# A background part of the attention groups, issued ahead of the group's outputs

## The chip, the cores and the metric

The kernel runs on one core of a Trainium2 chip. The metric is the device time of one execution in microseconds (us).

## The reference

One block of a vision transformer over 8 images of 224 x 224 pixels, all in float32. Each image becomes 3136 patches of 48 numbers and two class rows, so N = 3138 rows of C = 128.

```python
h = concat(cls_tok, cls, patches @ W.T + b)                   # (8, 3138, 128)
x = layernorm(h)
q, k, v = heads(x @ Wqkv.T + bqkv)                            # 8 heads of 16
q, k = rope(q), rope(k)
a = softmax(q @ k.T * 16 ** -0.5) @ v
h = h + (merge(a) @ Wproj.T + bproj)
y = layernorm(h)
s = softmax(mean(y, rows) @ Wg + bg); e = argmax(s)           # one expert of 16 per image
h = h + s[e] * (y @ We[e] + be[e])
```

## The kernel before

**Attention.** The main work is 8 images x 8 heads of attention over 3138 x 3138 scores. The keys lie in 25 tiles of at most 128 rows; each tile is taken against two halves of the queries (1570 columns each), which gives 50 strips a head. The strips are laid end to end and cut into 78 units of 1008 columns. For a unit TensorE computes scores into one of three PSUM buffers S (`qk`, line 1035): two matmuls of 504 columns or their pieces, one on the rows 0 to 49 of the array and one on rows 64 to 113. ScalarE takes exp of the unit (line 621) into one of six slots of the ring E. When all units of a strip are there, TensorE multiplies them with the values (`pv`, line 1058): 128 rows, four column tiles of 32, accumulated over 25 strips in a bank PO[half]. The outputs of a half are copied out by VectorE (`copy_out`, line 861, counted by `o_out`) and stored.

**Groups.** Three units make a group; a head has 26, numbered 0 to 25. In group i TensorE issues the scores of the three units of the next group (in group 25 those of the next head's first units), and then the outputs of the strips that are complete, `GROUP_STRIPS[i]`: two strips, in groups 8 and 22 one. Each score waits for the exponential that frees its buffer, three units back (`probs`). The outputs of group 13 (`SECOND`) start the second half.

**Background.** The rest of the block is cut into pieces and these into parts of one or two matmuls, and the tables `A_AT` and `C_AT` put at most one part into a group. The A pieces prepare the next image: embed (line 952, 51 rows of the array), turn (a transpose, line 955), value (line 957), query and key (line 964). The C pieces finish the image before: project (line 987), turn (line 990), route (line 972), gate (lines 976 and 977), expert (line 992). An image has 91 A parts and 65 C parts. They write the bank PO that the outputs of this half don't use: bank 1 in groups 1 to 12, bank 0 from group 14. A parts are issued for the first seven turns of the image loop, C parts for the last seven. The first part of a piece waits (`background`, lines 1095 to 1112) until the bank's outputs are copied out and until VectorE has drained the piece before it (`a_drained`, `c_drained`). VectorE drains a piece with one operation (lines 707, 717, 732, 746, 822, 832, 854) and then works on what it read. Heads 0, 5 and 6 have parts up to group 25, which there is the last part of a piece.

**Ends of a half.** `background_over(1)` in group 13, ahead of the outputs, and `background_over(0)` at the end of a head hold TensorE until the last piece in that bank is drained, since the next outputs write it.

**Other waits around it.** ScalarE's exponential waits for its scores, and for each third unit also for the strips that read the slot of E which it overwrites (`used`). The DMA queue is SP's alone; it waits for drained pieces and is paced by the count of scores. The shift of the scores by row maxima (`maxima`, `MAXIMA_AT`) is in the program, but its lines 1000 to 1015 have no instructions in the trace.

Of the kernel before, what the change touches and what calls it, by code (L numbers as in the profile page):

```python
# [117 lines left out]
MAXIMA_AT = (5, 0)  # L118
# [3 lines left out]
def bank_of(group):  # L122

    return 1 if group < SECOND else 0


def pieces_in(at, bank):

    return sorted({i for group, (i, part) in at.items() if bank_of(group) == bank})
# [44 lines left out]
def wait_apart(engine, sem, count, passed):  # L174


    engine.wait_ge(sem, count)
    engine.sem_inc(passed, 1)
# [6 lines left out]
def vit_tower(nc, io, out):  # L185
# [11 lines left out]
    def following(b, k=1):  # L197

        return nc.s_assert_within(b + k, k, B - 1, skip_runtime_bounds_check_because="the If around it sees to it")
# [5 lines left out]
    with ctx:  # L205
# [725 lines left out]
        def _(pe):  # L931
# [5 lines left out]
            def before_piece(a, i, bank, part):  # L937

                kind, g = A_PIECES[i]
                if part == 0:  # L940
                    if kind == "embed" and g == 0:
                        pe.wait_ge(pixels_in, 32 * a + 32)
                    elif kind == "turn":
                        pe.wait_ge(xn_ready, NG * a + g + 1)
                    elif kind == "value":

                        pe.wait_ge(a_drained, NA * a + NG + g + 1)
                if kind in ("embed", "turn", "value"):
                    for t in tiles(kind, g, part):
                        r, at = rows_of(t), (t % 4) * C  # L950
                        if kind == "embed":
                            last = nc.tensor.matmul(bank[0:r, at:at + C], XS[:, t * P:t * P + r], WE[:],  # L952
                                                    start=True, stop=True)
                        elif kind == "turn":
                            last = nc.tensor.transpose(bank[:, at:at + r], XN[0:r, t, :], ident[0:r, 0:r])  # L955
                        else:
                            last = nc.tensor.matmul(bank[0:r, at:at + C], XNT[:, t * P:t * P + r], WV[:],  # L957
                                                    start=True, stop=True)
                else:
                    side = A_KINDS.index(kind) - 3  # L960
                    s, w = CHUNKS[g]
                    w0 = w // 4 * 2
                    x, y = (0, w0) if part == 0 else (w0, w)
                    last = nc.tensor.matmul(bank[:, x:y], WQK[:, side, :], XNT[:, s + x:s + y], start=True, stop=True)  # L964
                if part == parts_of(kind, g) - 1:
                    last.then_inc(a_issued, 1)

            def after_piece(turn, i, bank, part):
                kind, g = C_PIECES[i]
                if kind == "route":  # L970
                    pe.wait_ge(routed, 4 * turn + 1)
                    last = nc.tensor.matmul(bank[0:1, 0:EXPERTS], mean[:], WG[:], start=True, stop=True)
                elif kind == "gate":
                    pe.wait_ge(routed, 4 * turn + 4)
                    pe.wait_ge(expert_in, 32 * turn + 32)
                    nc.tensor.matmul(bank[:, 0:1], ones[:], gate[:], start=True, stop=True)
                    last = nc.tensor.matmul(bank[:, 4:4 + C], ones[:], BS[:], start=True, stop=True)
                else:
                    if part == 0:
                        if kind == "project" and g == 0:  # L980
                            pe.wait_ge(attn_ready, turn + 1)
                        elif kind == "turn":
                            pe.wait_ge(xn2_ready, NG * turn + g + 1)
                    for t in tiles(kind, g, part):
                        r, at = rows_of(t), (t % 4) * C
                        if kind == "project":
                            last = nc.tensor.matmul(bank[0:r, at:at + C], NUM[:, t * P:t * P + r], WP[:],  # L987
                                                    start=True, stop=True)
                        elif kind == "turn":
                            last = nc.tensor.transpose(bank[:, at:at + r], XN[0:r, t, :], ident[0:r, 0:r])  # L990
                        else:
                            last = nc.tensor.matmul(bank[0:r, at:at + C], XNT[:, t * P:t * P + r], WS[:],  # L992
                                                    start=True, stop=True)
                if part == parts_of(kind, g) - 1:
                    last.then_inc(c_issued, 1)
# [90 lines left out]
            with pe.Fori(0, B) as b:  # L1086
                for h in range(HEADS):
                    a_at, c_at = A_AT.get(h, {}), C_AT.get(h, {})

                    def background(i):  # L1090

                        bank = bank_of(i)
                        if i in c_at:
                            piece, part = c_at[i]
                            with pe.If(b > 0):
                                if part == 0:

                                    pe.wait_ge(o_out[bank], HEADS * b + h + 1 - bank + 1)
                                    if piece:
                                        pe.wait_ge(c_drained, NCP * b + piece)  # L1100
                                after_piece(b, piece, PO[bank], part)
                        if i in a_at:
                            piece, part = a_at[i]
                            with pe.If(b < B - 1):
                                if part == 0:

                                    pe.wait_ge(o_out[bank], HEADS * b + h + 1 - bank + 1)
                                    if piece:
                                        pe.wait_ge(a_drained, NA * following(b) + piece)
                                    if pieces_in(c_at, bank):  # L1110
                                        pe.wait_ge(c_drained, NCP * b + pieces_in(c_at, bank)[-1] + 1)
                                before_piece(following(b), piece, PO[bank], part)

                    def background_over(i):

                        a_last, c_last = pieces_in(a_at, i)[-1:], pieces_in(c_at, i)[-1:]
                        if a_last:
                            with pe.If(b < B - 1):
                                wait_apart(pe, a_drained, NA * following(b) + a_last[0] + 1, passed)
                        if c_last:  # L1120
                            with pe.If(b > 0):
                                wait_apart(pe, c_drained, NCP * b + c_last[0] + 1, passed)

                    for i in range(GPH):
                        if i < GPH - 1:
                            for u in range(SLOTS * i + SLOTS, SLOTS * i + 2 * SLOTS):
                                qk(b, h, u)
                        elif h < HEADS - 1:
                            for u in range(SLOTS):
                                qk(b, h + 1, u)  # L1130
                        else:
                            with pe.If(b < B - 1):
                                for u in range(SLOTS):
                                    qk(following(b), 0, u)
                        if i == SECOND:
                            background_over(1)
                        for k in GROUP_STRIPS[i]:
                            pv(b, h, k)
                        if (h, i) == MAXIMA_AT:
                            with pe.If(b + (1 - needed) * B < B - 1):  # L1140
                                wait_apart(pe, o_out[1], HEADS * b + h + 1, passed)
                                maxima(following(b))
                        background(i)
                    background_over(0)
            for i in range(NCP):

# [58 lines left out]
```

## Time and profile before

| | |
|---|---|
| runs | 5007.18, 5010.64, 5011.85 us; median 5010.64 |
| profiled execution | 5005.1 us |
| its span | 5003.3 us |
| TensorE, matmuls | 4700.4 us busy, 94% |
| TensorE, weight loads | 2303.2 us, 46% |
| ScalarE | 4615.3 us, 92% |
| VectorE | 1180.1 us, 24% |
| GpSimd | 61.4 us, 1% |
| mean granted clock of TensorE | 0.98 |

The span runs from the first to the last instruction of the profiled execution; the device time has a little around it. Matmuls are pipelined and their ends are modelled, so TensorE's busy share is not its share of peak. An average over the span mixes groups with a part and groups without one.

### The profile page before, as it was taken

What the parts mean: (1) busy time and instruction counts of PE and PEld (TensorE: products, weight loads), DVE (VectorE), ACT (ScalarE), POOL (GpSimd) and SP (SyncE); (2) the same over time, 40 slices, a digit from 0 to 9 for tenths busy, and PEclk for the clock granted to TensorE, in tenths of its full rate; (3) what the DMA queues carried; (4) which work ended last, traced back from release to release, by engine and by line L of the source; (5) the groups of instructions that cost most, each with busy time, mean ns of one, the idle gap of its engine ahead of it and who ended that gap; (6) DMA issues with size and microseconds to landing.
All of it is one profiled execution on the core that took longest, in us unless ns stands there. A gap on an engine that the chain in (4) does not pass through costs nothing.

```text
span 5003.3 us, 120613 instructions
## 1 busy us (share of the span) xinstructions
PE 4700.4 (94%) x42756; PEld 2303.2 (46%) x42756; DVE 1180.1 (24%) x2985; ACT 4615.3 (92%) x5018; POOL 61.4 (1%) x76
## 2 busy tenths in 40 slices
PE   3899999999999999999999999999999999999994
PEld 3444444444444444444444444444444444444442
DVE  7113102332023310234111430124202332000114
ACT  0899999999999999999999999999999999999992
POOL 0000000000000000000000000000000000000000
PEclk7999999999999999999999999999999999999996
DMA  4323331431333332442333332342331441333212
GB/s 140 61 64 81 67 49 42 109 94 33 64 64 102 80 54 41 91 101 53 66 53 94 86 65 46 65 102 75 60 62 42 118 86 28 64 57 76 35 30 69
DMA packets 133232, 346.37 MB, mean 69 GB/s; under 512 B 22093, under 2 KB 94232, under 8 KB 119320
## 3 DMA queue, kind: packets, MB, share of 16 engines
q1 hardware_dynamic: 132656, 338.44, 32.2%
q8 instruction: 393, 6.44, 0.6%
q14 instruction: 183, 1.50, 0.1%
HBM read 219.67 MB, written 118.68 MB: 68 GB/s over the span
## 4 chain that ended last, share of the span: by engine, by line
PE 72%; ACT 18%; issue 5%; DVE 3%; DMA 1%; ACTq 1%; SPq 0%; DVEq 0%
PE PO L1058 35%; PE S L1035 28%; ACT E L621 18%; PE PO L964 2%; PE PO L987 2%; PE PO L957 1%; PE PO L992 1%; PE PO L952 1%; PE PO L955 1%; PE PO L990 1%; ACTq L619 0%; DVE QB L746 0%; DVE XN L690 0%; DVE PARTS L761 0%; DVE QSH L755 0%
## 5 line engine op out<-in xcount | busy, mean ns | idle before, releaser
L621 ACT ACTIVATE E<-S 128x1008 f32<-128x1008 f32 x4992 | 4608.9, 1032 | 282.2 <-PE S L1035 249.7
L1058 PE MATMUL PO<-E,VX 128*32 128x393 f32 (+4 forms) x27136 | 2485.2, 484 | 12.8 <-issue 10.1
L1035 PE MATMUL S<-QA,KA 50*128 50x504 f32 (+27 forms) x13120 | 1961.0, 388 | 151.6 <-ACT E L621 80.6
L1035 PEld LDWEIGHTS S<-QA,KA 50*128 50x128 f32 x13120 | 1223.4, 183 | 897.5 <-ACT E L621 618.9
L1058 PEld LDWEIGHTS PO<-E,VX 128*32 128x32 f32 x27136 | 763.9, 108 | 1060.9 <-issue 468.0
L861 DVE COPY OB<-PO 128x393 f32<-128x393 f32 x128 | 72.3, 565 | 891.6 <-PE PO L1058 889.0
L964 PE MATMUL PO<-XNT,WQK 128*128 128x224 f32 x448 | 149.9, 425 | 31.4 <-DVE QB L746 30.8
L707 DVE COPY H<-PO 128x512 f32<-128x512 f32 (+1 forms) x56 | 35.5, 634 | 525.3 <-PE PO L952 524.9
L854 DVE SCALAR_TENSOR_TENSOR VRES<-PO,gcol,VRES 128x512 f32<-128x512 f32 (+1 forms) x56 | 38.6, 693 | 488.2 <-PE PO L992 487.9
L822 DVE TENSOR_TENSOR VRES<-PO,H 128x512 f32<-128x512 f32 (+1 forms) x56 | 35.4, 632 | 485.2 <-PE PO L987 485.1
L732 DVE TENSOR_TENSOR VRES<-PO,BV 128x512 f32<-128x512 f32 (+1 forms) x56 | 35.4, 634 | 481.0 <-PE PO L957 481.0
L964 PEld LDWEIGHTS PO<-XNT,WQK 128*128 128x128 f32 x448 | 73.3, 201 | 149.4 <-issue 109.2
L746 DVE TENSOR_SCALAR QB<-PO,BQK 128x448 f32<-128x448 f32 (+1 forms) x112 | 76.7, 684 | 265.1 <-PE PO L964 262.0
L987 PE MATMUL PO<-WP,XN 128*128 128x128 f32 (+1 forms) x400 | 93.8, 328 | 37.2 <-DVE XN L806 35.2
L987 PEld LDWEIGHTS PO<-WP,XN 128*128 128x128 f32 (+1 forms) x400 | 59.4, 194 | 125.6 <-issue 122.6
L596 POOL COPY VX<-VH 128x400 f32<-128x400 f32 x64 | 52.1, 815 | 4705.8 <-DMA VH<-v_scratch 3245.8
L952 PEld LDWEIGHTS PO<-WE,DX 51*128 51x128 f32 (+1 forms) x400 | 61.4, 200 | 96.5 <-issue 95.6
L992 PEld LDWEIGHTS PO<-WS,XNT 128*128 128x128 f32 (+1 forms) x400 | 58.6, 191 | 98.4 <-issue 95.5
L957 PEld LDWEIGHTS PO<-WV,XNT 128*128 128x128 f32 (+1 forms) x400 | 59.0, 192 | 94.2 <-issue 93.2
L952 PE MATMUL PO<-WE,DX 51*128 51x128 f32 (+1 forms) x400 | 95.6, 334 | 2.1 <-issue 2.1
L717 DVE COPY XNT<-PO 128x512 f32<-128x512 f32 (+1 forms) x56 | 35.0, 625 | 255.0 <-PE PO L955 255.0
L992 PE MATMUL PO<-WS,XNT 128*128 128x128 f32 (+1 forms) x400 | 93.1, 325 | 1.5 <-DVE VRES L854 1.5
(80 smaller groups left out, 1144.3 us busy)
## 6 DMA issues: line engine op xcount, KB each, us to landing
QA<-qk_scratch SPq DMA_DIRECT2D x384, 196.1 KB
KA<-qk_scratch SPq DMA_DIRECT2D x384, 196.1 KB
qk_scratch<-PARTS SPq DMA_DIRECT2D x96, 448.0 KB, 3.0
o_scratch<-OB SPq DMA_DIRECT2D x128, 196.5 KB, 2.0
v_scratch<-VRES SPq DMA_DIRECT2D x32, 400.0 KB, 2.7
VH<-v_scratch SPq DMA_DIRECT2D x64, 200.0 KB, 3.2
DX<-r_scratch SPq DMA_DIRECT2D x48, 196.5 KB
XN<-o_scratch SPq DMA_DIRECT2D x48, 196.5 KB
```

Of the source, the lines that this page charges most:

```text
L596: nc.gpsimd.tensor_copy(VX[par][:, :, 0:HD], VH[par][:]).then_inc(v_staged, 1)
L621: nc.scalar.activation(E[:, at:at + UW].rearrange("p (n w) -> p n w", w=BW), S[u % SLOTS][:, :, 0:BW], ACT.Exp, scale=SCALE).then_inc(prob ...
L746: nc.vector.tensor_scalar(QB[:, 0:w], bank[:, 0:w], BQK[:, side:side + 1], None, ALU.add).then_inc(a_drained, 1)
L861: nc.vector.tensor_copy(OB[:], PO[half][:, 0:JW]).then_inc(o_out[half], 1)
L952: last = nc.tensor.matmul(bank[0:r, at:at + C], XS[:, t * P:t * P + r], WE[:], start=True, stop=True)
L955: last = nc.tensor.transpose(bank[:, at:at + r], XN[0:r, t, :], ident[0:r, 0:r])
L957: last = nc.tensor.matmul(bank[0:r, at:at + C], XNT[:, t * P:t * P + r], WV[:], start=True, stop=True)
L964: last = nc.tensor.matmul(bank[:, x:y], WQK[:, side, :], XNT[:, s + x:s + y], start=True, stop=True)
L987: last = nc.tensor.matmul(bank[0:r, at:at + C], NUM[:, t * P:t * P + r], WP[:], start=True, stop=True)
L992: last = nc.tensor.matmul(bank[0:r, at:at + C], XNT[:, t * P:t * P + r], WS[:], start=True, stop=True)
L1035: last = nc.tensor.matmul(S[u % SLOTS][0:r, n, at:at + w], KA[par][rows_, kt * P:kt * P + r].bitcast(F32R), QA[par][rows_, q0:q0 + w].bitc ...
L1058: last = nc.tensor.matmul(PO[half][32 * j:32 * j + 32, to:to + c1 - c0], VX[par][0:r, kt, :], E[0:r, c0 % EW:c0 % EW + c1 - c0], start=kt ...
```

## The change

The call of `background(i)` is moved from the end of a group to the place between its scores and its outputs, behind `background_over(1)` where there is one. In the group of `MAXIMA_AT` it is not called; no part is assigned to that group. Nothing else is changed: no part, no wait and no table.

```diff
                         if i == SECOND:
                             background_over(1)
+                        if (h, i) != MAXIMA_AT:
+                            background(i)
                         for k in GROUP_STRIPS[i]:
                             pv(b, h, k)
                         if (h, i) == MAXIMA_AT:
                             with pe.If(b + (1 - needed) * B < B - 1):
                                 wait_apart(pe, o_out[1], HEADS * b + h + 1, passed)
                                 maxima(following(b))
-                        background(i)
                     background_over(0)
```

## Rows read from the trace of the kernel before

**Rows 1.** The page's costliest groups: line, engine, operation; busy, mean ns; idle before.
```profile
L621 ACT ACTIVATE E<-S 128x1008 f32<-128x1008 f32 x4992 | 4608.9, 1032 | 282.2 <-PE S L1035 249.7
```

**Rows 2.** The chain that ended last, in head 2 of image 3: start, us, what.
```profile
2096.82 1.48 PE PO L1058 x16
2098.30 0.42 PE PO L957 x2
2098.71 1.02 PE S L1035 x6
```

**Rows 3.** Whom TensorE's matmuls waited for: us in total, times, longest.
```profile
PE S L1035 <- DVE VRES L854: 7.5, 7, 1.1
PE S L1035 <- DVE XNT L832: 7.1, 7, 1.0
PE S L1035 <- DVE H L707: 7.1, 7, 1.0
...
PE PO L1058 <- ACT E L621: 0.4, 1, 0.4
```

**Rows 4.** Timeline, end of head 0 of image 3: start, us, engine, operation [idle before].
```profile
2002.82 0.48 PE L952 MATMUL PO<-WE,DX 51*128 51x128 f32 x2
2003.35 0.69 DVE L707 COPY H<-PO 128x512 f32<-128x512 f32 x1 [9.43 <-PE PO L952]
...
2004.32 1.01 PE L1035 MATMUL S<-QA,KA 50*128 50x116 f32 x8 [1.01 <-DVE H L707]
...
2004.91 2.81 ACT L621 ACTIVATE E<-S 128x1008 f32<-128x1008 f32 x3 [1.32 <-PE S L1035]
...
2005.26 2.68 PE L1058 MATMUL PO<-E,VX 128*32 128x393 f32 x16
```

**Rows 5.** Timeline of ScalarE at the ends of heads 5 and 6.
```profile
2380.97 1.91 ACT L621 ACTIVATE E<-S 128x1008 f32<-128x1008 f32 x2 [1.27 <-PE S L1035]
...
2455.82 1.92 ACT L621 ACTIVATE E<-S 128x1008 f32<-128x1008 f32 x2 [1.33 <-PE S L1035]
```

**Rows 6.** Busy us by stretch (PE, PEld, DVE, ACT, POOL), granted clock, DMA.
```profile
803.90:807.20 3.30, 3.30 (x20) 1.64 (x24) 1.08 (x5) 2.45 (x3) 0.00 (x0) 0.51 0.17 63
...
4254.80:4258.10 3.30, 3.30 (x24) 1.43 (x16) 0.00 (x0) 2.43 (x4) 0.16 (x1) 0.51 1.03 245
```

**Rows 7.** Timeline of TensorE: embed parts, groups 2 and 12; value parts, same groups.
```profile
1938.94 0.37 PE L952 MATMUL PO<-WE,DX 51*128 51x128 f32 x1
1938.95 0.49 PE L1035 MATMUL S<-QA,KA 50*128 50x504 f32 x1
1939.15 0.27 PE L952 MATMUL PO<-WE,DX 51*128 51x128 f32 x1
1939.18 0.48 PE L1035 MATMUL S<-QA,KA 50*128 50x464 f32 x2
...
1966.63 0.37 PE L952 MATMUL PO<-WE,DX 51*128 51x128 f32 x1
...
2086.58 0.49 PE L957 MATMUL PO<-WV,XNT 128*128 128x128 f32 x2
...
2115.39 0.49 PE L957 MATMUL PO<-WV,XNT 128*128 128x128 f32 x2
```

**Rows 8.** Timeline around groups 8 and 9 of head 2, image 3.
```profile
2102.56 0.54 PE L1058 MATMUL PO<-E,VX 128*32 128x393 f32 x4
...
2104.97 0.51 PE L1035 MATMUL S<-QA,KA 50*128 50x504 f32 x3 [0.37 <-ACT E L621]
2105.41 0.54 PE L1058 MATMUL PO<-E,VX 128*32 128x393 f32 x4
...
2104.79 2.84 ACT L621 ACTIVATE E<-S 128x1008 f32<-128x1008 f32 x3
2107.82 1.91 ACT L621 ACTIVATE E<-S 128x1008 f32<-128x1008 f32 x2 [0.19 <-PE S L1035]
```

**Rows 9.** One branch of `background` on TensorE's queue: ns min/median/max.
```profile
L1104 PEldq COMPARE_BRANCH  x728: 67/68/360, 150.7 to 4679.7; - x182
```

## The prediction

> **What bounds the kernel now.** I read the page's engine shares first, then its costliest groups, the chain of waits in order of time, who waited for whom, and at last the timeline of a few stretches. ScalarE runs 4,992 exponentials [rows 1] and is 92% busy, TensorE 94%; neither view alone says which is the bound, so the stages have to be read. In a group with a part, the chain lies wholly on TensorE: outputs 1.48 us, the part 0.42, scores 1.02, then outputs again [rows 2], 2.9 us a group, where ScalarE needs 2.84 for its three exponentials and then idles 0.19 [rows 8]. So groups with a part are set by TensorE, groups without one by ScalarE.
>
> The list of waits says something that speaks against the obvious hope, that the part would fill a wait of the outputs. In the whole span TensorE's outputs waited for an exponential 0.4 us, once [rows 3]. There is nothing to fill there. But three rows beside it name a wait of TensorE at a score, for VectorE's copies of H, XNT and VRES: 7 times each, 21.7 us in all. These are the ends of heads 0, 5 and 6, whose last part is issued in group 25, right ahead of `background_over(0)`. The timeline of one such end [rows 4]: the part starts at 2002.82, VectorE copies it out at 2003.35 for 0.69 us, and the next score starts only at 2004.32, 1.50 us after the part began. ScalarE runs dry and is idle 1.32 us; at the other two ends 1.27 and 1.33 [rows 5].
>
> After such a stop the clock sometimes falls. The outputs that follow that stop take 2.68 us [rows 4] where 1.48 is usual [rows 2], and the granted clock in stretches of this kind is 0.51, that is 1.2 GHz for nearly all of it; TensorE had been idle 1.01 us before. Four of the 21 ends show this; the first and the last of the four are given [rows 6].
>
> **The change, part by part.** It adds no instruction, but turns the order scores, outputs, part into scores, part, outputs, in 156 parts of each of 7 turns (91 before-attention parts, 65 after-attention parts), 1,092 in all. The part's waits and its two branches move with it. No DMA is issued by the moved code, and SP's and POOL's queues are not passed; their waits on drained pieces are met about 1.5 us earlier.
>
> *The ends of heads 0, 5, 6.* The last part is now followed by the outputs of group 25, so the drain (1.50 us from the part's start [rows 4]) lies under the part itself, 0.42, and outputs, 1.48 [rows 2]: 1.90 us, 0.4 to spare. What is late next is only the ordinary idle after a group with a part, 0.19 us [rows 8]. Gain: 7 x (1.32 + 1.27 + 1.33) = 27.4 us, less 21 x 0.19 = 4.0, so 23.4 us. The slow clock after four of them goes too: 4 x (2.68 - 1.48) = 4.8 us. Sum 28.2 us. If the cover were gone, at most the stall of before would return.
>
> *Parts on all 128 rows (value, turn, query, key, project, expert).* The three phases still follow each other and each still changes operands once in a cycle. So the sum of a group, 1.48 + 0.42 + 1.02, stays. From the third score to the outputs 0.44 us pass (2104.97 to 2105.41 [rows 8]); no row shows a part behind a score. Bounds: nothing, if the change of operands from score to part costs what score to outputs does, and in each direction some hundredths of a us a part; I take nothing, since the part keeps both a score and outputs as neighbours.
>
> *Embed parts.* Here the neighbour matters. Embed uses 51 rows of the array, the scores 50 rows in either half. Today a score matmul starts at 1938.95, between the two passes of the part (1938.94 and 1939.15), and the first score of the part's own half starts at 1939.18, 0.24 us after the part [rows 7]: one half of the array scores while the other embeds. That is why an embed group takes (1966.63 - 1938.94) / 10 = 2.77 us and a value group (2115.39 - 2086.58) / 10 = 2.88 [rows 7]. After the change an embed part stands between the third score and outputs that need all rows. Bounds: nothing, if the part's weights load while the third score streams, so that it delays the outputs by the same 0.24 that it now delays the first score; above, the whole overlap is lost, 25 x 7 = 175 parts x 0.11 = 19 us. The row nearest is the 0.24, so I take a low value, 4 us.
>
> The Trainium skill, in "TensorE: Matmul & The Clock Gate", section "Part 3: Packing small matmuls — row/col tiling", says that a weight load overlaps matmuls in flight only when its row group differs, and that matmuls start and end in program order. By the first half embed, sharing rows with one score half, would have its load exposed, and the sum would come by the 19 instead of the 4. The second half does not agree with rows 7, where a later score starts between the two passes of an earlier part. These sentences price nothing here; the case is the first rival.
>
> *Waits that are passed earlier.* A piece's first part waits until the piece before it is drained, and the outputs now queue behind that wait, and behind them the next scores. Parts start where outputs start now, 2102.56 and 2105.41 in the tightest place, the one-strip group [rows 8]: 2.85 us apart against 1.50 for a drain. All parts of a run move alike, so VectorE's distances stay. I cost this at nothing; without the cover it would show as TensorE waiting at parts.
>
> *Outputs 0.4 us later in the group.* ScalarE's third exponential waits, in groups 9 to 12 and 22 to 25, for the group's first strip. In rows 8 that strip ends at about 2105.41 + 0.87 = 2106.28, plus 0.42 = 2106.70, against a third exponential at about 2104.79 + 2 x 0.9 = 2106.6: 0.1 late, and ScalarE has 0.19 us idle behind it. I take 1 us, between 0 and 5.
>
> *Branches.* A branch takes 68 ns, at most 360 [rows 9]. It now runs behind the third score, which covers 0.44 us [rows 8], instead of behind 1.5 us of outputs. I cost it at nothing; without the cover it is the slow rival.
>
> Sum: -28.2 + 4 + 1 = -23 us. The profiled execution took 5005.1 us, with 1.8 around its span, and lies 5.5 under the median 5010.64. On the median: 4987.
>
> **The rivals.**
> 1. *The overlap of embed is lost whole.* For it: an all-rows neighbour on one side, and the value groups' 2.88. Against it: the part's other neighbour is still a score in the same half. -28.2 + 19 + 1 = -8 us: 5002.
> 2. *Slower: the part's issue is no longer covered.* The place is the gap between third score and part in every moved part. If the branch is exposed at 68 ns: 1,092 x 0.068 = 74 us against the 23, so 5062. It decides from 23 / 1,092 = 0.021 us a part on, and is slower by over 10 us from 0.030. For it: TensorE is the bound there, so each 0.01 us shows. Against it: 0.44 us of score lies over it, and a branch of 68 ns leaves most of that over.
> 3. *The change does nothing.* The ends' stalls turn up elsewhere (the first groups of heads 1, 6, 7 wait for something else late, such as the copy-out), as the drains are due anyway. Against it: the same first groups run without a stop in the other heads. 5010.
>
> **How the numbers follow.** Forecast 0.57, rival 1 0.19, rival 2 0.15, rival 3 0.09. The forecast's own range, embed from 0 to 10 and the late outputs from 0 to 3, with 3 us either way on the stalls, is -31 to -12: 4979 to 4999. The range down to 4975 and up to 5010 takes in rivals 1 and 3 and leaves out rival 2. About 0.2%, 10 us, is what a measurement of this kernel can tell from no change. Faster by more: the forecast and a third of rival 1, 0.63. Within: the rest of it and rival 3, 0.22. Slower: 0.15.
>
> **What would show it.** Right: no wait of TensorE's scores for H, XNT or VRES; no gap of 1.3 us on ScalarE at the start of heads 1, 6, 7; no half clock there. Embed groups near 2.77 us, value groups at 2.88. Wrong: embed groups at 2.88 (rival 1); value and expert groups above 2.9 with TensorE idle between scores and part (rival 2); TensorE waiting at parts for VectorE. The half clock at the turn of the image is not touched and may shift by some us either way.

## The result and the profile after

The change takes 4986.92 us (median of 5 runs, 4985.07 to 4990.11) against 5010.64 (5 runs, 5007.18 to 5011.85): ratio 0.9955, 95% interval 0.9940 to 0.9969, that is 15 to 30 us less. The profiled execution is the slowest of the five (4990.11 us). Its span is 4988.3 us, 15.0 less than the one of before; why that is less than the medians say is told below (the turn of the image).

The costliest group on the page after answers to [rows 1]: ScalarE's idle time ahead of exponentials falls from 282.2 to 253.9 us.

```profile
L621 ACT ACTIVATE E<-S 128x1008 f32<-128x1008 f32 x4992 | 4623.1, 1030 | 253.9 <-PE S L1035 207.7
```

TensorE's waits after the change (us in total, times, longest). The three rows of [rows 3] in which scores wait for VectorE's copies of H, XNT and VRES are gone, and the outputs' one wait for an exponential is what it was.

```profile
PE S L1035 <- ACT E L621: 82.1, 225, 2.8
...
PE PO L1058 <- ACT E L621: 0.4, 1, 0.4
```

The timeline at the end of head 0 of image 3, to be laid beside [rows 4]: start, us, engine, operation.

```profile
1998.61 4.78 ACT L621 ACTIVATE E<-S 128x1008 f32<-128x1008 f32 x5
1998.93 1.24 PE L1035 MATMUL S<-QA,KA 50*128 50x504 f32 x7
2000.01 0.38 PE L952 MATMUL PO<-WE,DX 51*128 51x128 f32 x2
2000.32 1.53 PE L1058 MATMUL PO<-E,VX 128*32 128x393 f32 x16
2000.43 0.69 DVE L707 COPY H<-PO 128x512 f32<-128x512 f32 x1 [9.44 <-PE PO L952]
...
2001.78 1.10 PE L1035 MATMUL S<-QA,KA 50*128 50x116 f32 x8
```

The part stands at 2000.01, between scores and outputs. VectorE's copy runs from 2000.43 to 2001.12, wholly under the outputs (2000.32 to 1.53 us later), and the scores of the next head's group 0 follow at 2001.78 with no idle time noted before them. ScalarE has no gap in its five exponentials. Where [rows 5] have 1.27 and 1.33 us idle, at the ends of heads 5 and 6, ScalarE now runs on as well.

The chain in head 2 of image 3, the stretch of [rows 2]: nearly the same three lengths (scores vary by some hundredths of a us from group to group), with the part ahead of the outputs.

```profile
2082.13 1.46 PE PO L1058 x16
2083.58 1.11 PE S L1035 x7
2084.70 0.42 PE PO L957 x2
```

TensorE's timeline around embed parts (groups 2 and 12 of head 0) and value parts (the same groups of head 2), to be laid beside [rows 7].

```profile
1935.98 0.38 PE L952 MATMUL PO<-WE,DX 51*128 51x128 f32 x2
1936.30 0.52 PE L1058 MATMUL PO<-E,VX 128*32 128x393 f32 x1
...
1963.85 0.38 PE L952 MATMUL PO<-WE,DX 51*128 51x128 f32 x2
...
2081.64 0.49 PE L957 MATMUL PO<-WV,XNT 128*128 128x128 f32 x2
2082.06 0.54 PE L1058 MATMUL PO<-E,VX 128*32 128x393 f32 x4
...
2110.51 0.49 PE L957 MATMUL PO<-WV,XNT 128*128 128x128 f32 x2
```

Over these ten groups an embed group takes (1963.85 - 1935.98) / 10 = 2.79 us, before 2.77, and a value group (2110.51 - 2081.64) / 10 = 2.89, before 2.88. Over all embed parts of the two traces that follow one another by a group, the mean is 2.783 us both before and after; for value it is 2.878 and 2.876. From part to outputs pass 0.32 us for embed and 0.42 for value.

The busy time by stretch (us of PE, PEld, DVE, ACT, POOL, then granted clock, DMA): first the end of head 0 above, then the turn from image 2 to image 3.

```profile
1999.00:2003.00 4.00, 4.00 (x39) 2.20 (x41) 2.03 (x6) 3.96 (x5) 0.00 (x0) 1.00 0.02 4
...
1925.00:1932.50 7.50, 5.00 (x27) 2.28 (x29) 0.36 (x1) 5.05 (x6) 0.52 (x1) 0.57 0.50 114
```

The clock stays at 2.4 GHz over this end of a head (1.00), where [rows 6] have 0.51. At the turn of the image it is half for most of the stretch (0.57).

**Where the time went**, read off the starts of the 4,992 exponentials in the two profiled executions:

| stretch, summed over the images | before, us | after, us | difference |
|---|---|---|---|
| heads 1 and 7, first two groups, head 6, first group (7 images each) | 128.9 | 99.4 | -29.5 |
| head 0, groups 3 to 25 (7 images) | 447.2 | 447.6 | +0.4 |
| heads 2 to 5 (6 images) | 1804.1 | 1804.9 | +0.8 |
| head 0, groups 0 to 2 (8 images) | 78.2 | 91.2 | +13.0 |

### The profile page after: what moved, and what is told of

It is laid out like the page before. It is cut to its first block, busy times and chain, and to the rows that moved or that the text cites. A ratio compares the mean times of both kernels' runs of the same rounds, so it can differ in the third digit from the quotient of the medians.

```text
span 4988.3 us, 120613 instructions
## 1 busy us (share of the span) xinstructions
PE 4708.4 (94%) x42756; PEld 2367.7 (47%) x42756; DVE 1181.5 (24%) x2985; ACT 4629.5 (93%) x5018; POOL 60.4 (1%) x76
## 4 chain that ended last, share of the span: by engine, by line
PE 73%; ACT 17%; issue 5%; DVE 3%; DMA 1%; ACTq 1%; SPq 0%; DVEq 0%
PE PO L1058 35%; PE S L1035 29%; ACT E L621 17%; PE PO L964 2%; PE PO L987 2%; PE PO L957 1%; PE PO L992 1%; PE PO L952 1%; PE PO L955 1%; PE PO L990 1%; DVE QB L746 0%; ACTq L619 0%; DVE PARTS L761 0%; DVE QSH L755 0%; DVE QB L756 0%
## 5 line engine op out<-in xcount | busy, mean ns | idle before, releaser
L621 ACT ACTIVATE E<-S 128x1008 f32<-128x1008 f32 x4992 | 4623.1, 1030 | 253.9 <-PE S L1035 207.7
L1035 PE MATMUL S<-QA,KA 50*128 50x504 f32 (+30 forms) x13120 | 1939.0, 390 | 132.3 <-ACT E L621 82.1
L1035 PEld LDWEIGHTS S<-QA,KA 50*128 50x128 f32 x13120 | 1209.2, 184 | 1310.4 <-ACT E L621 1074.2
L1058 PEld LDWEIGHTS PO<-E,VX 128*32 128x32 f32 x27136 | 800.5, 109 | 978.8 <-issue 541.4
L717 DVE COPY XNT<-PO 128x512 f32<-128x512 f32 (+1 forms) x56 | 35.0, 626 | 245.7 <-PE PO L955 245.7
L957 PE MATMUL PO<-WV,XNT 128*128 128x128 f32 (+1 forms) x400 | 92.7, 324 | 0.0
L952 PE MATMUL PO<-WE,DX 51*128 51x128 f32 (+1 forms) x400 | 80.1, 295 | 1.9 <-issue 1.9
L832 DVE COPY XNT<-PO 128x512 f32<-128x512 f32 (+1 forms) x56 | 35.0, 625 | 192.7 <-PE PO L990 192.7
```

The lines of the kernel that those rows point to most:

```text
L621: nc.scalar.activation(E[:, at:at + UW].rearrange("p (n w) -> p n w", w=BW), S[u % SLOTS][:, :, 0:BW], ACT.Exp, scale=SCALE).then_inc(prob ...
L1035: last = nc.tensor.matmul(S[u % SLOTS][0:r, n, at:at + w], KA[par][rows_, kt * P:kt * P + r].bitcast(F32R), QA[par][rows_, q0:q0 + w].bitc ...
L1058: last = nc.tensor.matmul(PO[half][32 * j:32 * j + 32, to:to + c1 - c0], VX[par][0:r, kt, :], E[0:r, c0 % EW:c0 % EW + c1 - c0], start=kt ...
```

## The experiments

Times are medians; each is compared with runs of the kernel before on the same chip, whose medians were 5009.25 to 5010.27 us.

**Only group 25's part moved.** All other parts stand behind the outputs as before; the edit is shown against the kernel before.

```diff
+                        if i == GPH - 1:
+                            background(i)
                         for k in GROUP_STRIPS[i]:
                             pv(b, h, k)
...
-                        background(i)
+                        if i < GPH - 1:
+                            background(i)
```

> Only the part of group 25 is issued ahead of the outputs; all other parts stand where they stood before. Theory (the gain is the drain wait at the ends of heads 0, 5 and 6): the 21 stops go, 28 to 30 us less than before, 4980 to 4988 us, so as fast as the change or up to 6 us faster, since embed parts keep their place; TensorE's scores wait no more for H, XNT, VRES. Rival (the gain comes from the new order of all 1,092 parts): 21 parts of 1,092 give half a us, 5010 us.

Measured: 4983.97 us, ratio 0.9946 (0.9932 to 0.9960). Twenty-one parts give all of the gain; by the medians this run is even 3 us faster than the change. The waits of scores for VectorE are gone as they are in the change.

**All parts moved but group 25's**, the complement, also against the kernel before.

```diff
+                        if i < GPH - 1 and (h, i) != MAXIMA_AT:
+                            background(i)
                         for k in GROUP_STRIPS[i]:
                             pv(b, h, k)
...
-                        background(i)
+                        if i == GPH - 1:
+                            background(i)
```

> All parts are issued ahead of the outputs but those of group 25, which stay behind them. Theory (the gain is the drain wait at the ends): the 21 stops stay, ScalarE idle 1.3 us at each; the rest of the order is worth -1 to +8 us, so 5009 to 5019 us. Rival (the order of all parts pays): 4988 us.

Measured: 5013.63 us, ratio 1.0007 (0.9998 to 1.0016): 1,071 moved parts gain nothing. By the medians they cost 3 us, as the run above says too; the medians of the kernel before differ by up to 1.4 us from one set of runs to another. TensorE's waits in the profiled execution, which at 5026.53 us is the slowest of eleven, have the three rows back, 22.4 us in all:

```profile
PE S L1035 <- DVE H L707: 7.8, 7, 1.2
PE S L1035 <- DVE VRES L854: 7.5, 7, 1.1
PE S L1035 <- DVE XNT L832: 7.1, 7, 1.0
```

**No part moved, the wait moved.** The wait over bank 0 goes from the end of a head into the next head's group 0, behind its scores; only the outputs that follow there write that bank.

```diff
-                    def background_over(i):
+                    def background_over(i, a_at=a_at, c_at=c_at):
...
                         if i == SECOND:
                             background_over(1)
+                        if i == 0 and h > 0:
+                            before_over(0)
...
-                    background_over(0)
+                    before_over = background_over
+                    if h == HEADS - 1:
+                        background_over(0)
```

> The order of before, scores, outputs, part; only the wait of background_over(0) is moved from the end of a head to the next head's group 0, behind its scores and ahead of its outputs. Theory (it is the place of the drain wait that costs): the 21 stops go without moving any part, 4980 to 4988 us. Rival (a part next to the turn of the head costs time whatever waits): the gap at the start of heads 1, 6, 7 stays over 1 us, 5005 to 5012 us.

Measured: 4986.99 us, ratio 0.9953 (0.9940 to 0.9967). Without moving one part this gains what the change gains. In its trace the first row of the table above takes 101.6 us against 128.9; heads 2 to 5 take 1808.0, 3.9 more than before, so the wait has a small price at its new place. What cost time was that a wait for a drain stood right behind the part that is drained.

**Embed parts between the two strips.** A part then has outputs, all rows of the array, on both sides. The edit is shown against the change.

```diff
-                        if (h, i) != MAXIMA_AT:
+                        between = i in a_at and A_PIECES[a_at[i][0]][0] == "embed" and i < GPH - 1
+                        if not between and (h, i) != MAXIMA_AT:
                             background(i)
-                        for k in GROUP_STRIPS[i]:
+                        for n, k in enumerate(GROUP_STRIPS[i]):
+                            if between and n == len(GROUP_STRIPS[i]) - 1:
+                                background(i)
                             pv(b, h, k)
```

> The change, but embed parts of two-strip groups other than group 25 are issued between the group's two strips, with all-rows neighbours on both sides. Theory (an embed part overlaps the scores that stand next to it, on the other half of the rows): without a score beside it an embed group takes 2.85 to 2.90 us instead of 2.77, 10 to 20 us more than the change, 4997 to 5007 us. Rival (the score neighbour does not matter): 4987 us, embed groups at 2.77 us.

Measured: 5013.02 us, ratio 1.0004 (0.9995 to 1.0013), 26 us more than the change and more than was expected. TensorE's timeline, groups 2 and 12 of head 0:

```profile
1944.58 0.49 PE L952 MATMUL PO<-WE,DX 51*128 51x128 f32 x2
1945.00 0.54 PE L1058 MATMUL PO<-E,VX 128*32 128x393 f32 x4
...
1974.17 0.49 PE L952 MATMUL PO<-WE,DX 51*128 51x128 f32 x2
```

A group takes (1974.17 - 1944.58) / 10 = 2.96 us, 0.17 more than in the change, and 0.42 pass from part to outputs. That is above the 2.88 of a value group, so more than the overlap is lost. The next run tells how much more.

**Value parts between the two strips**, the same edit for the value parts, which are as many and take all rows, shown against the run above.

```diff
-                        between = i in a_at and A_PIECES[a_at[i][0]][0] == "embed" and i < GPH - 1
+                        between = i in a_at and A_PIECES[a_at[i][0]][0] == "value" and i < GPH - 1
```

> The change, but value parts of two-strip groups, 25 an image as embed has, are issued between the group's two strips. Theory (besides the lost overlap, a part between strips adds one change of operands to the group, about 0.09 us, which a value part pays as an embed part does): 175 x 0.09 = 16 us more than the change, 5003 us, so that about 10 of the 26 us of the run with embed parts between the strips are lost overlap. Rival (place costs nothing for a part on all rows, all 26 us are lost overlap): 4987 us.

Measured: 4999.42 us, ratio 0.9982 (0.9973 to 0.9991), 12.5 us more than the change. Groups 2 and 12 of head 2:

```profile
2084.20 0.49 PE L957 MATMUL PO<-WV,XNT 128*128 128x128 f32 x2
...
2113.80 0.49 PE L957 MATMUL PO<-WV,XNT 128*128 128x128 f32 x2
```

A group takes 2.96 us, 0.07 more than the 2.89 in the change: 175 x 0.07 = 12 us. (One of the ten groups has a single strip and keeps its order.) A part between strips splits the outputs in two phases, so TensorE changes operands once more in a group; that this change is what costs the 0.07 is a reading, since no run varies it alone. An embed part there pays the same 0.07 and loses its overlap, 0.17 - 0.07 = 0.10 us.

**Embed on all rows.** The change, with the embed weights padded with zeros to 128 rows and the same columns. Two clears ahead of the first loads are added.

```diff
-        WE = sb("WE", [3 + FEAT, C])
+        WE = sb("WE", [P, C])
...
+            nc.gpsimd.memset(DX[:], 0.0).then_inc(wide_set, 1)
+            nc.gpsimd.memset(WE[:], 0.0).then_inc(wide_set, 1)
...
-                            last = nc.tensor.matmul(bank[0:r, at:at + C], XS[:, t * P:t * P + r], WE[:],
+                            last = nc.tensor.matmul(bank[0:r, at:at + C], DX[:, t * P:t * P + r], WE[:],
```

> The change, with the embed weights padded with zeros from 51 to 128 rows, so that an embed matmul takes all rows of the array for the same columns and the same result; two clears are added ahead of the first loads, a few us at the start. Theory (an embed part overlaps scores on the other half of the rows, before and after the change alike): embed groups go from 2.77 to 2.88 us as the value groups, 10 to 20 us more than the change besides the start, 5000 to 5010 us. Rival (the rows do not matter): 4987 us and the start, embed groups at 2.77 us.

Measured: 5007.25 us, ratio 0.9994 (0.9985 to 1.0003), 20 us more than the change. TensorE's timeline, groups 2 and 12 of head 0:

```profile
1942.66 0.49 PE L956 MATMUL PO<-WE,DX 128*128 128x128 f32 x2
1943.08 0.54 PE L1062 MATMUL PO<-E,VX 128*32 128x393 f32 x4
...
1971.51 0.49 PE L956 MATMUL PO<-WE,DX 128*128 128x128 f32 x2
```

An embed group takes (1971.51 - 1942.66) / 10 = 2.88 us, a value group's time, and 0.42 pass to the outputs. With 51 rows it is 2.79 and 0.32. Of the 20 us, 16.1 lie in head 0's groups 3 to 25 (463.7 us against 447.6); the rest is not located. So the number of rows makes the difference, and in the change, too, an embed part overlaps the scores beside it. The weight loads (PEld) of group 2 show how, first in the change, then in this run:

```profile
1935.65 0.19 PEld L1035 LDWEIGHTS S<-QA,KA 50*128 50x128 f32 x2 [0.17 <-ACT E L621]
1935.77 0.41 PEld L952 LDWEIGHTS PO<-WE,DX 51*128 51x128 f32 x2
...
1942.23 0.19 PEld L1039 LDWEIGHTS S<-QA,KA 50*128 50x128 f32 x2
1942.66 0.30 PEld L956 LDWEIGHTS PO<-WE,DX 128*128 128x128 f32 x2 [0.24 <-issue]
```

With 51 rows the part's load starts 0.12 us after the loads of the last two scores, one on each half of the rows, and ahead of the part's own matmul at 1935.98. With 128 rows it starts 0.43 us after them, together with the matmul at 1942.66.

**Every part under two branches.**

```diff
                             with pe.If(b > 0):
+                              with pe.If(b < B):
                                 if part == 0:
...
                             with pe.If(b < B - 1):
+                              with pe.If(b < B):
                                 if part == 0:
```

> The change, with every part under a second branch that is always taken the same way. Forecast (the branch lies under the third score): 0 to 5 us more than the change, 4987 to 4992 us. Rival 2 (the issue of a part is not covered): 1,092 x 0.068 = up to 74 us more, 5020 to 5061 us.

Measured: 4987.46 us, ratio 0.9954 (0.9941 to 0.9968), no different from the change. But the program that ran has no second branch. The branches on the line of the A parts' first condition (ns min/median/max):

```profile
L1105 PEldq COMPARE_BRANCH  x728: 67/68/360, 149.1 to 4663.5; - x182
```

They are 728, as many as in [rows 9], the lines of the second condition have no instruction, and TensorE's queue ran 1,417 branches in this run and in the change alike. `b < B` holds in every turn of the loop, which is presumably why it was left out. So this run is the change once more, and that it lies within the forecast says nothing on rival 2. What does is the trace of the change itself: of 1,061 parts that follow a score there, each starts at least 0.21 us after the last branch has ended, so the branch is covered.

**Both kernels profiled again**, unchanged.

> The kernel before, profiled once more, to see whether the 9.8 us that the first three groups of an image take in the trace of before (8.0 without a stop) belong to the order or to the execution. If they belong to the order, the sum over eight images stays near 78 us; if to the execution, it moves by several us.

> The change, profiled once more, for the same: if the 11.4 us of the first three groups of an image belong to the order, their sum over eight images stays near 91 us; if to the execution, it moves by several us towards 78.

Measured, one execution each: 5010.37 us before and 4982.17 after, 28.2 us apart. The first three groups of the eight images sum to 82.1 us before (78.2 in the first profile) and 84.5 after (91.2). So they move by 4 and 7 us between executions of one kernel. The granted clock goes with them. At the first turn of the image, 20 us in the first profile of before and of after (columns as in [rows 6]):

```profile
726.00:746.00 20.00, 17.52 (x168) 8.05 (x169) 2.05 (x6) 18.02 (x21) 0.52 (x1) 1.00 0.69 114
...
727.00:747.00 20.00, 17.70 (x132) 8.73 (x129) 0.57 (x1) 14.16 (x16) 0.52 (x1) 0.74 0.55 103
```

Over the seven turns such stretches have a mean granted clock of 0.91 before and 0.83 after in the first pair, and of 0.88 in both profiles of the second. So the +13.0 of the table go with a longer half clock in one execution, and in the second pair, at an equal clock, 2.4 are left. Whether the new order lengthens the half clock is not shown: four traces with embed parts behind the outputs have sums of 78.2 to 86.2 us, five with them ahead 83.1 to 92.1.

**Two images a turn of TensorE's loop**, on the run with only group 25's part moved; the loop body is written out twice. The second wait of the value pieces, which the first implies, is left out there.

```diff
-            with pe.Fori(0, B) as b:
-                for h in range(HEADS):
+            with pe.Fori(0, B // 2) as pair:
+                for turn_ in range(2):
+                    b = nc.s_assert_within(2 * pair + turn_, turn_, B - 2 + turn_, ...)
+                    for h in range(HEADS):
```

> The run with only group 25's part moved, and TensorE's image loop written out twice, so that it turns 4 times instead of 8; the other engines' loops stay. Theory (at a turn TensorE waits for nothing but its own loop branch, 3.4 us long, then scores at 1.2 GHz for a while): four of the seven turns between images go, about 1.75 us in the last group and 2.5 us in the three groups behind it each, 4 x 4.2 = 17 us, so 4962 to 4972 us. Rival (the first group of an image waits for loads or copies of that image): no change, 4984 us.

Measured: 4976.05 us, ratio 0.9928 (0.9915 to 0.9942), 8 us less than its base by the medians, where 12 to 22 were expected. Its five runs lie at 4966, 4970 and three times 4976 to 4977 us. The profiled executions are 13.0 us apart (spans 4981.4 and 4968.4), and head 0's first three groups in them 13.3 (86.2 and 72.9). The timeline of ScalarE and TensorE from image 2 to image 3, first in the change, where the loop turns:

```profile
1923.19 1.53 PE L1058 MATMUL PO<-E,VX 128*32 128x393 f32 x16
1924.42 2.81 ACT L621 ACTIVATE E<-S 128x1008 f32<-128x1008 f32 x3 [1.72 <-issue]
...
1927.50 1.74 PE L1035 MATMUL S<-QA,KA 50*128 50x116 f32 x8 [2.78 <-ACT E L621]
```

and in this run, where it runs on:

```profile
1914.17 1.53 PE L1058 MATMUL PO<-E,VX 128*32 128x393 f32 x16
1915.23 6.43 ACT L621 ACTIVATE E<-S 128x1008 f32<-128x1008 f32 x7 [1.55 <-PE S L1035]
...
1916.30 0.56 PE L1035 MATMUL S<-QA,KA 50*128 50x116 f32 x3 [0.60 <-ACT E L621]
```

TensorE's stop of 2.78 us is down to 0.60. But ScalarE's stop, 1.72 us ahead of the first exponential of the image, stays at 1.55: the 1.75 that I had put down to TensorE's turn is not TensorE's. The branch of TensorE's loop in the change, ns min/median/max, where the shortest is the one that leaves the loop:

```profile
L1086 PEldq COMPARE_BRANCH  x8: 67/3737/4031, 728.1 to 4893.0; - x8
```

**ScalarE's image loop written out twice as well.**

```diff
-            with act.Fori(0, B) as b:
+            with act.Fori(0, B // 2) as pair:
+                for turn_ in range(2):
```

> The run with two images a turn of TensorE's loop, and ScalarE's image loop written out twice as well. Theory (the stop of 1.4 us in the last group of an image is ScalarE's own loop branch): four of seven go, 4 x 1.75 = 7 us, 4966 to 4971 us. Rival (ScalarE waits there for the scores of the next image): no change, 4976 us.

Measured: 4963.05 us, ratio 0.9906 (0.9889 to 0.9922), the fastest of all. The same place:

```profile
1907.70 11.88 ACT L621 ACTIVATE E<-S 128x1008 f32<-128x1008 f32 x13
```

Thirteen exponentials without a gap over the end of the image: that stop was ScalarE's own loop. The last group of images 0, 2, 4 and 6 takes 2.67 us each, where it took 4.35 to 4.53: 7.1 us in all, as expected. The medians are 13 us apart, the spans of the profiled executions 6.8.

## Why the prediction came out, point by point

- **The ends of heads 0, 5 and 6.** Right, in mechanism and size. Forecast -28.2 us with the clock's share, read off -29.5 in the first pair of profiles and -28.6 in the second. Moving 21 parts, or only the wait behind them, gives the gain alone; moving all the others gives none. At the five ends that were looked at no half clock follows any more.
- **Parts on all rows at nothing.** Right: value groups 2.878 and 2.876 us. It holds for this place only; between strips the same part costs 0.07 us. One reading beside it was off, without a share in the sum: 2.84 us is the time from the first start to the last end of three exponentials, not what ScalarE needs for a group; in heads 6 and 7 of image 0, which have no part, a group takes 2.72 us.
- **Embed parts at 4 us.** This term was too large. Embed groups take 2.783 us before and after, and head 0's later groups 0.4 us more in all; the ten groups shown above, 2.77 and 2.79, are too few to tell. The mechanism held: the part keeps an overlap with the scores, and rival 1 fell. Its price was right: with all rows an embed group takes the 2.88 us that rival 1 gave it, 16 us in head 0 where it had 19.
- The page "TensorE: Matmul & The Clock Gate" of the Trainium skill, section "Part 3: Packing small matmuls — row/col tiling", has loads overlap matmuls in flight only across row groups, in the sentence that the prediction uses. The run on all rows agrees as to what is lost where every row is taken (0.10 us a part). With 51 rows the part shares its rows with one of the two scores ahead of it, and its load starts 0.12 us after theirs, while both still run; by that sentence alone the load should have been exposed, and the trace does not agree.
- **Waits passed earlier, late outputs, branches, 1 us.** Right as a sum: heads 2 to 5 moved by 0.8 us over six images. Rival 2 fell: the groups of value parts are no longer than before, and the branches end before their parts start. No run here doubled a branch.
- **The turn of the image at nothing.** This step missed. It was named as untouched, to shift by some us either way, and had no term and no width in the sum. In the first pair of profiles it took back 13.0 of the 29.5 us, which is why that pair is only 15.0 us apart; in the second it took 2.4 of 28.6. The first is a longer half clock (0.83 against 0.91 over the turns). That the clock is half there after a stop of 2.78 us is seen; why it stays half for longer in one execution than in another stays open.
- **The sum.** That -23 was forecast and -23.7 measured is partly luck. The sum took 5 us off the gain at the ends, and by the medians 5 to 6 us were lost; but the sum had 4 of them on the embed parts, where 0.4 is found, and none on the turn of the image.
- **Rival 3** fell: nothing else came late at the ends.

## What to carry to other kernels

Look in the list of waits for a small one that recurs at the seams, here 21.7 us of TensorE in 5,003: what it costs is the idle time of the engine behind it plus the slow clock that may follow. Where a wait for a drain stands right behind the work that is drained, put independent work between the two; it is enough to move that one piece of work, or the wait itself. And give the seams that a change does not touch a term and a width of their own: here the clock there took back 13 of 29 us in one pair of executions, and next to nothing in another.

## What the runs showed that was not expected

The loops' own turns cost about as much as the change gains. Writing TensorE's image loop out twice and then ScalarE's too brought 21 us (medians 4983.97, 4976.05, 4963.05 us), though only four of seven turns went; if the other three cost the same, all seven would come to 21 x 7 / 4 = 37 us, an estimate. How the 21 divide is less sure than the medians say (8 and 13), since the runs with TensorE's loop alone spread over 10 us: by the profiled executions it is 13.0 us for TensorE's loop and 6.8 for ScalarE's, which is what was expected of ScalarE's.

A part between two strips costs 0.07 us a group more than one ahead of them, whether it takes all rows or not; one more change of operands is the likely reason.
